# A decoder layer on one core: the triangular inverses by subtracting from later columns, transposed on chip, and the first expert's weights split earlier

**Profiler page.** The page is one execution under the profiler, slowest core; times in us unless marked ns, Lnnn a source line. Parts: engine busy times, 40 slices in busy tenths (PEclk is TensorE's granted clock), DMA queues, the critical chain, the costliest instruction groups (busy, mean ns, idle before and its releaser), DMA issues.

```text
span 1039.1 us, 15122 instructions
## 1 busy us (share of the span) xinstructions
PE 862.5 (83%) x5676; PEld 666.4 (64%) x5676; DVE 539.4 (52%) x942; ACT 336.0 (32%) x538; POOL 211.9 (20%) x301
## 2 busy tenths in 40 slices
PE   5977668831689998899744799999999999999995
PEld 2544334531456555565324688998989999999985
DVE  4686538990225444444547875264264742228371
ACT  3340003400123223332334673153153621126361
POOL 0313170000401220122123042122132321112221
PEclk9997889955568879878966899999999999999998
DMA  5716669107845465663047986055065641018360
GB/s 188 248 51 194 203 155 373 65 0 200 249 138 135 142 189 150 192 198 100 25 156 245 298 304 237 30 185 199 30 203 173 231 155 34 30 30 267 120 211 23
DMA packets 97507, 165.12 MB, mean 159 GB/s; under 512 B 33455, under 2 KB 66223, under 8 KB 97323
## 3 DMA queue, kind: packets, MB, share of 16 engines
q1 hardware_dynamic: 90650, 149.33, 45.5%
q0 software_dynamic: 5936, 14.95, 4.6%
q10 hardware_dynamic: 864, 0.10, 0.1%
HBM read 130.09 MB, written 37.14 MB: 161 GB/s over the span
## 4 chain that ended last, share of the span: by engine, by line
PE 53%; DVE 20%; DMA 13%; issue 5%; ACT 5%; SPq 2%; POOLq 0%; POOL 0%; DVEq 0%; ACTq 0%
PE PS L508 49%; DMA ST<-in_GU 6%; DVE TU L1060 3%; DVE GWL L1204 3%; DVE MI L1064 3%; DMA AB<-Ad 3%; ACT GWH L922 2%; DVE BB L1033 2%; SPq L288 1%; PE PS L750 1%; DVE kT L1006 1%; PE PS L684 1%; DVE BC L1160 1%; ACT TR L870 1%; DMA al<-in_alpha 1%
## 5 line engine op out<-in xcount | busy, mean ns | idle before, releaser
L508 PE MATMUL PS<-GWH,XTH 128*128 128x384 f32 (+1 forms) x576 | 192.2, 334 | 7.4 <-DVE XTL L1199 5.5
L508 PE MATMUL PS<-GWH,XTL 128*128 128x384 f32 (+1 forms) x576 | 188.1, 327 | 0.0
L508 PE MATMUL PS<-GWL,XTH 128*128 128x384 f32 (+1 forms) x576 | 187.7, 326 | 0.0
L508 PEld LDWEIGHTS PS<-GWH,XTH 128*128 128x128 f32 x576 | 111.0, 193 | 11.2 <-issue 10.8
L508 PEld LDWEIGHTS PS<-GWL,XTH 128*128 128x128 f32 x576 | 111.2, 193 | 0.4
L1204 DVE TENSOR_TENSOR GWL<-ST,GWH 128x1536 fp32r<-128x1536 f32 (+1 forms) x64 | 102.1, 1624 | 17.7 <-ACT GWH L922 17.2
L508 PEld LDWEIGHTS PS<-GWH,XTL 128*128 128x128 f32 x576 | 110.6, 192 | 0.0
L1216 DVE TENSOR_TENSOR HH<-HH,PS 128x384 f32<-128x384 f32 x72 | 37.3, 518 | 126.1 <-ACT HH L929 125.0
L922 ACT ACTIVATE GWH<-ST 128x1536 fp32r<-128x1536 f32 (+1 forms) x64 | 86.9, 1380 | 24.4 <-DMA ST<-in_GU 24.2
L929 ACT ACTIVATE HH<-PS 128x384 f32<-128x384 f32 x72 | 33.3, 462 | 186.1 <-PE PS L508 180.4
L508 PE MATMUL PS<-DWH,HTH 128*128 128x512 f32 x198 | 81.3, 411 | 2.4 <-DVE HTL L1209 2.3
(11 more groups left out here) (213 smaller groups left out, 1403.6 us busy)
## 6 DMA issues: line engine op xcount, KB each, us to landing
ST<-in_GU SPq DMA_DIRECT2D x48, 768.0 KB, 6.6
ST<-in_DN SPq DMA_DIRECT2D x24, 768.0 KB, 6.1
XGd<-ZR SPq DMA_DIRECT2D x38, 390.0 KB, 9.7
CT<-in_ctxT SPq DMA_DIRECT2D x8, 1444.0 KB, 11.4
CN<-in_ctx SPq DMA_DIRECT2D x8, 1280.0 KB
ST<-in_GU SPq DMA_DIRECT2D x16, 512.0 KB, 5.4
AB<-Ad SPq DMA_DIRECT2D x8, 625.0 KB
Ed<-EB SPq DMA_DIRECT2D x8, 625.0 KB
```

Of the source, the lines that this page charges most:

```text
L508: return pe.matmul(o, l, r, start=start, stop=stop)
```

**Timings so far.**

| what | value |
|---|---|
| median of 3 runs | 1037.66 us (1036.63 to 1042.9) |
| the profiled execution: own time, span | 1040.74 us, 1039.1 us |
| busy PE, DVE, ACT, POOL | 862.5, 539.4, 336.0, 211.9 us |

**Computes.**

```python
# 1. gated delta rule with 16 heads of 32, on layernorm(x)
q, k = l2norm(conv_silu(silu(x @ Wq.T + bq))), l2norm(conv_silu(silu(x @ Wk.T + bk)))
v = conv_silu(silu(x @ Wv.T + bv))
a, b = sigmoid(x @ Wa.T + ba), sigmoid(x @ Wb.T + bb)
S = a * S - a * b * outer(S @ k, k) + b * outer(v, k)       # for each token in turn
o = q @ S;  x = x + o @ Wo.T + bo
# 2. cross attention of layernorm(x) to 722 context rows, with a mask
x = x + softmax(q @ ctx.T * scale + mask * NEG) @ ctx
# 3. mixture of 8 experts, top 2, on rmsnorm(layernorm(x)), hidden size 1408
x = x + y + alpha * sum(combine[e] * ((silu(y @ G[e].T) * (y @ U[e].T)) @ Dn[e].T))    # y = layernorm(x)
```

**Patch.** The inverse is held with its rows first, as `MI[pair, s, a]`. Once column r is final, its products with the block's row r are subtracted from all later columns: for columns up to 31 on VectorE, for the last four columns of the third block on GpSimd. TensorE transposes each `MI[:, s, :]` and ScalarE copies it to `MT` for all batches; the store to and the reload from memory are gone. The scans run in place in three buffers. The last quarter of the queries' convolution, their squares and norms move into the first step of the third phase. Couplings are stored and loaded only in the parts that are used. Some buffers of the third phase are single instead of double. The loads of the first expert's weights start once the last batch is solved, and five of its twelve pieces are split inside the last two steps; the first expert's other pieces follow in changed order.

```diff
@@ VectorE: the inverse @@
-            for s in range(1, LAST):
-                n0 = 0 if s < 32 else NB - 1
-                ...
-                last = tt(upper[0], upper[1], upper[2], ALU.mult)
-                if lower:
-                    last = tt(lower[0], lower[1], lower[2], ALU.mult)
-                own(last)
-                last = dve.tensor_reduce(upper[3], upper[0], AX_X, ALU.add, negate=True)
-                if lower:
-                    last = dve.tensor_reduce(lower[3], lower[0], AX_X, ALU.add, negate=True)
-                own(last)
+            for r in range(31):
+                m, w = 31 - r, r + 1
+                t = TU[:, 0:NB * m * w].rearrange("p (i s a) -> p i s a", i=NB, s=m)
+                col = MI[:, r, 0:96].rearrange("p (i a) -> p i a", i=NB)[:, :, 0:w].unsqueeze(2).broadcast_to([P, NB, m, w])
+                target = MI[:, r + 1:32, 0:96].rearrange("p s (i a) -> p i s a", i=NB)[:, :, :, 0:w]
+                own(tt(t, col, DG[:, :, r, r + 1:32].unsqueeze(3).broadcast_to([P, NB, m, w]), ALU.mult))
+                tt(target, target, t, ALU.subtract).then_inc(S("mi_col"), 1)
+                dve.wait_ge(S("mi_col"), r + 1)
@@ GpSimd: the last columns @@
+            tap_matrices(tap_mats[1], 1)
+            for r in range(LAST - 1):
+                if r:
+                    pool.wait_ge(S("mi_col"), min(r, 31))
+                ...
+                own(pool.tensor_tensor(t, MI[:, r, a0:a0 + r + 1].unsqueeze(1).broadcast_to([P, LAST - s0, r + 1]),
+                                       DG[:, NB - 1, r, s0:LAST].unsqueeze(2).broadcast_to([P, LAST - s0, r + 1]), ALU.mult))
+                pool.tensor_tensor(target, target, t, ALU.subtract).then_inc(S("mi_tail"), 1)
+                pool.wait_ge(S("mi_tail"), r + 1)
@@ TensorE and ScalarE: the transposes @@
+            for n in range(MT_STEPS):
+                ...
+                    last = pe.transpose(PS[4 + n % 2][0:T, (s % 4) * P:(s % 4 + 1) * P], MI[:, s, :], ident[:])
+                last.then_inc(S("mt_pe"), 1)
+                act.activation(MT[:, :, 4 * n:4 * n + 4].rearrange("t b s -> t s b"),
+                               PS[4 + n % 2][0:T, :].rearrange("t (s b) -> t s b", s=4), ACT.Copy).then_inc(S("mt_ev"), 1)
@@ TensorE: the first step @@
+                if t == 0:
+                    convolve(1, PBq, PS[4:8], [KC - 1], [0])
...
+                if t == 0:
+                    convolve(1, PBq, PS[4:8], [KC - 1], [1])
...
+                if t == 0:
+                    query_norms()
+                    pe.wait_ge(S("wo_in"), 16)
@@ SyncE @@
-            decay_rows(0)
-            decay_rows(1)
+            for b in range(NE):
+                decay_rows(b)
...
-                sp.dma_start(Ed[b], EB[p][:]).then_inc(S(f"ed_out{p}"), 16)
-                if b + 2 < B:
-                    decay_rows(b + 2)
+                sp.dma_start(Ed[b], EB[b % NE][:].rearrange("r (h t) -> r h t", h=H)).then_inc(S(f"ed_out{b % NE}"), 16)
                 sp.wait_ge(S("bb_done"), b + 1)
-                sp.dma_start(Bd[b], BB[p][:]).then_inc(S(f"bd_out{p}"), 16)
+                for i, s0, w in BLK:
+                    sp.dma_start(Bd[b, s0:s0 + w, H * s0:], BB[p][s0:s0 + w, H * s0:]).then_inc(S(f"bd_out{p}"), 16)
                 if b:
-                    diagonal_blocks(b - 1)
+                    diagonal_blocks(b - 1, BLK)
+                if b + NE < B:
+                    sp.wait_ge(S(f"ed_out{b % NE}"), 16 * (b // NE + 1))
+                    decay_rows(b + NE)
...
-            sp.wait_ge(S("xn_all"), B)
+            sp.wait_ge(S("wo_pe"), B)
+            sp.wait_ge(S("wm_done"), WM_STEPS * B)
+            sp.wait_ge(S("ot_ev"), B)
@@ ScalarE and VectorE: the first expert's weights (EARLY = 5) @@
+                if t == B:
+                    act.wait_ge(S("wo_pe"), B)
+                    weights_high(0, 0)
+                    weights_high(0, 1)
+                if t == B + 1:
+                    for n in range(2, EARLY):
+                        weights_high(0, n)
...
+                if t == B:
+                    weights_low(0, 0)
+                    weights_low(0, 1)
+            for n in range(2, EARLY):
+                weights_low(0, n)
```

More of the change, by code:

```diff
@@ L56, in decoder_layer @@
     LAST = BLK[NB - 1][2]
-    CUT = 16
+    NE = 3
+    MT_STEPS = LAST // 4
+    CPL = H * (BLK[1][2] + BLK[2][2])
     S2H = S2 // 2
@@ L152, in decoder_layer @@
         after_b = cur[0]
+        EB = [place(cur, f"EB{p}", [T, H * T]) for p in range(NE)]
+        DI = [place(cur, f"DI{p}", [T, H, T]) for p in (0, 1)]
+        BB = [place(cur, f"BB{p}", [T, H * T]) for p in (0, 1)]
+        after_c = cur[0]
+        Wk = place(cur, "Wk", [P, KC, D])
+        gT = place(cur, "gT", [32, B, T])
+        Wab = place(cur, "Wab", [P, KC, 32])
+        cur = [after_c]
+        MI = place(cur, "MI", [P, LAST, T])
+        DG = place(cur, "DG", [P, NB, LAST, LAST])
+        at_k = cur[0]
         kT = place(cur, "kT", [P, KC, B, T])
-        vT = at("vT", [P, KC, B, T], after_b)
+        vT = at("vT", [P, KC, B, T], at_k)
+        SQq = at("SQq", [P, KC, B, T], cur[0])
         xT = place(cur, "xT", [P, KC, B, T])
         Wq = place(cur, "Wq", [P, KC, D])
+        CWv = at("CWv", [P, KC, TAPS, P], cur[0])
         Wv = place(cur, "Wv", [P, KC, D])
@@ L167, in decoder_layer @@
         PBq = at("PBq", [P, KC, B, TP], later_phases - size([T, B, XW]))
[L168 to L185, removed]
-        cur = [after_b]
+        cur = [after_b]
+        MT = place(cur, "MT", [T, B * H, LAST])
+        BC = [place(cur, f"BC{p}", [BLK[-1][1], CPL]) for p in (0, 1)]
+        EE = [place(cur, f"EE{p}", [T, H, T]) for p in (0, 1)]
+        CWq = at("CWq", [P, KC - 1, TAPS, P], cur[0] - size([T, H * T]))
+        CWl = at("CWl", [P, TAPS, P], later_phases - size([P, TAPS, P]))
+        tap_mats = [[CWv[:, c] for c in range(KC)], [CWq[:, c] for c in range(KC - 1)] + [CWl[:]]]
+        assert size([P, KC - 1, TAPS, P]) <= size([T, H * T])
+        RR = place(cur, "RR", [T, D])
+        TU = at("TU", [P, NB * 16 * 16], after_c - size([P, NB * 16 * 16]))
+        solved = cur[0]
+        UU = [place(cur, f"UU{p}", [T, D]) for p in (0, 1)]
+        TR = [place(cur, f"TR{p}", [P, KC, T]) for p in (0, 1)]
+        NT = place(cur, "NT", [P, KC, T])
+        YN = [place(cur, f"YN{p}", [T, D]) for p in (0, 1)]
+        CT = [place(cur, "CT0", [P, KC, S2])]
+        MN = [place(cur, "MN0", [T, S2])]
+        PR = place(cur, "PR", [T, S2])
+        PT = place(cur, "PT", [P, len(S2T), T])
+        CN = [place(cur, "CN0", [P, len(S2T), D])]
+        CT.append(place(cur, "CT1", [P, KC, S2]))
+        MN.append(place(cur, "MN1", [T, S2]))
+        CN.append(place(cur, "CN1", [P, len(S2T), D]))
         bo_b = place(cur, "bo_b", [T, D])
@@ L190, in decoder_layer @@
         Wr = place(cur, "Wr", [P, KC, E])
[L191 to L204, removed]
-        cur = [later_phases]
-        GWH = place(cur, "GWH", [P, KC, 2 * HID], F32R)
-        GWL = place(cur, "GWL", [P, KC, 2 * HID], F32R)
+        cur = [later_phases]
+        ST = [place(cur, f"ST{n}", [P, 4 * 384]) for n in range(SLOTS)]
+        GWH, GWL = [], []
+        for c, (o, w) in enumerate(CH):
+            for half in (0, 1):
+                GWH.append(place(cur, f"GWH{2 * c + half}", [P, KC, w], F32R))
+                GWL.append(place(cur, f"GWL{2 * c + half}", [P, KC, w], F32R))
+                if 2 * c + half < EARLY:
+                    assert cur[0] <= solved
         DWH = place(cur, "DWH", [P, HC, D], F32R)
         DWL = place(cur, "DWL", [P, HC, D], F32R)
-        ST = [place(cur, f"ST{n}", [P, 4 * 384]) for n in range(SLOTS)]
         XG = place(cur, "XG", [P, XW])
@@ L247, in decoder_layer, with coupling_cols, diag_block @@
         Ad = dram("Ad", [B, H, T])
-        Md = dram("Md", [B * H, NB, LAST, LAST])
         XGd = dram("XGd", [ROWS, XW])
         out_rows = out.rearrange("b t d -> (b t) d")
+        def coupling_cols(rows, i):
+            at_i = H * (BLK[i][1] - BLK[1][1])
+            return rows[:, at_i:at_i + H * BLK[i][2]].rearrange("r (h s) -> r h s", h=H)
+        def diag_block(b, i, s0, w):
+            return diag_cols(Bd[b], i)[s0:s0 + w].rearrange("r h s -> h r s")
         def diag_cols(rows, i):
@@ L277, in decay_rows, with diagonal_blocks @@
             def decay_rows(b):
-                sp.dma_start(AB[b % 2][:], Ad[b].rearrange("h t -> (h t)").partition_broadcast(T)).then_inc(S(f"ab_in{b % 2}"), 16)
-            decay_rows(0)
-            decay_rows(1)
+                sp.dma_start(EB[b % NE][:], Ad[b].rearrange("h t -> (h t)").partition_broadcast(T)).then_inc(S(f"ab_in{b % NE}"), 16)
+            for b in range(NE):
+                decay_rows(b)
             zero_rows(range(Z_EARLY))
[L284 to L288, removed]
+            def diagonal_blocks(b, blocks):
+                sp.wait_ge(S(f"bd_out{b % 2}"), 16 * NB * (b // 2 + 1))
```

(165 more changed lines are left out.)

121 lines of the change are left out of this document (42 added, 79 removed).

**Outcome.** New time over old: 0.9681, so faster.

The changed kernel takes 1005.77 us (median of 4 runs, 1003.38 to 1006.99) against 1037.49 us before: ratio 0.9681, 95% interval 0.9643 to 0.9718, faster by 31.7 us. The profiled execution took 1005.65 us, its span is 1003.9 us (before: 1040.74 and 1039.1 us).

What follows compares the result with a forecast made beforehand. The path was taken as the VectorE inverse, its store and reload, the steps per batch and the expert weights' loads, in sequence. Gains of 46 - 13 + 2 + 9 = 44 us gave 993 us, range 971 to 1014.

Steps and rivals of the forecast that it cites:

- The inverse on VectorE: Third phase's triangular-block inverse: 31 steps of two VectorE operations, 44 us, 46 with handoffs, ending near 203 us.
- GpSimd's end: Inverse: GpSimd's 70 small operations cost at most 0.61 us each, start near 167 us and end near 210.
- The strongest way to be slower: Inverse: VectorE and GpSimd each take twice as long on one tile, first solve near 258, 1042 us; slower 0.02.
- The store and reload: Between inverse and first solve: both gone; with the new inverse, first solve near 214 instead of 260.6, 46 us earlier.
- The decay stage: Decay stage before the inverse: third buffer buys little, as loads still wait for an earlier batch's products; 2 us gained.
- What moved into the first step: First batch's step: query norms (10.8 us of TensorE) and a convolution's last quarter, together about 13 us given back.
- The early weights: Before the experts: five pieces loaded earlier gain at most 14 us, less VectorE work inside the last steps: 9 us.
- the forecast 44 us: Whole kernel: total gain forecast, 46 - 13 + 2 + 9 = 44 us.
- the misread first solve: Third phase: first solve matmul of the kernel before taken at 260.6 us, 103 us after the blocks landed at 157.2.

**Why the prediction was right, and which terms were off.**

The prediction was 993 us with a range of 971 to 1014; the kernel takes 1005.8 us, faster as forecast. The main cause is that the first solve of the third phase starts at 209.0 us instead of 246.8 us, in three parts: the diagonal blocks land 9.0 us earlier, the inverse takes 59.2 instead of 77.7 us, and 1.6 instead of 11.9 us lie between it and the first solve. The first batch's step, from its first solve to the first attention scores of the second step, gives 6.3 us back. No run put the old inverse back: its 18.5 us are read from the two traces, where VectorE's work on it fell from 76.7 to 45.2 us by its line groups.

**The inverse on VectorE was sized well.** The prediction took 44 us of work and 46 us with handoffs from the size of each operation; it was 45.2 us busy, 47 us in time.

**GpSimd's end was right by luck.** GpSimd works on the last four columns of the third block while VectorE does the others. Its end was put at about 210 us, 43 us after a start at 167 us, with operations of at most 0.61 us; it came at 207.3 us, 48 us after a start at 159.5 us. From the blocks' landing to the end of the inverse that is 59.2 us where 53 were forecast, and only the blocks' landing 9.0 us earlier made up for it. Operations took up to 0.93 us and 0.60 us in the mean, but none needs that: begun after VectorE's columns, the same 70 operations took 21.4 instead of 42.2 us, each at most 0.46 us. The strongest way to be slower was that both engines take twice as long side by side; half of it happened, since GpSimd doubled and VectorE did not change. GpSimd ended 11.6 us after VectorE mostly because it started 11 us after it: with the convolution's tap matrices, which it made first, made on ScalarE, it ended 3.9 us after VectorE, the first solve came 8.5 us earlier and the kernel took 995.4 us.

**The store and reload were sized from the wrong line.** The prediction took the matmul at 260.6 us for the first solve and forecast 46 us up to there. It was the second block's solve. The first one was at 246.8 us, and 6.6 us between the two were VectorE's wait for a scalar's load, issued behind many others, which the change issues earlier. Up to the first solve 37.8 us were gained, the decay stage's 9.0 us included. With a store and reload put back alone the kernel took 1018.9 us, 13.1 us more.

**The decay stage was worth more.** The prediction gave its third buffer 2 us, since a load would still wait for an earlier batch's products and the next products stand behind its scan. They do, but the waits shrank: VectorE's idle time ahead of the scans fell from 23.6 to 14.1 us (the fourth batch's scan waited 7.0 us before and 0.9 us now), and the blocks land 9.0 us earlier. With the rows loaded two batches ahead instead of three, and at another place in SyncE's order, they landed 11.0 us later, and the kernel took 1015.6 us; how much of that is the third buffer's alone isn't shown.

**What moved into the first step was sized nearly right.** About 13 us were forecast for the query norms and the last quarter of the queries' convolution in the first batch's step. The step grew from 40.3 to 46.6 us only, since the waits for the scalar (6.6 us) and for the couplings (1.8 us) went out of it: 46.6 less 31.9 is 14.7 us. Five runs that left the step alone took 43.6 to 46.3 us for it, so 14.7 us is the upper end. With the norms and the last quarter of the convolution put back ahead of the transposes the step took 30.0 us and the kernel 990.9 us, 14.9 us less: a cost of the change, and of where it put them.

**The early weights failed as a term.** The first expert's loads and splits ahead of the experts were given 9 us: at most 14 us for five pieces, brought down for 3.5 us of VectorE's work. In the profiled executions the stretch from the second step to the end fell from 752.0 to 748.4 us, and with the early loads and splits put back it took 752.4 us: about 4 us. That kernel took 1007.5 us, which the intervals don't tell from the changed kernel's 1005.8 us; in its profiled execution the stretches ahead of the second step, where the edit changes nothing, were 4.4 us shorter. What the prediction left out is where the splits stand. The 3.5 us are what two of the five take on VectorE; the other three took 5.1 us there while GpSimd scatters the last rows: the scatter took 5.57 us instead of 1.00 us, the first expert's rows were loaded 13.5 us after the scatter's start instead of 5.4 us, and ScalarE waited 7.4 us for them with pieces ready.

So of the forecast 44 us, 31.7 us came by the medians (35.2 us between the two profiled executions, of which that of the kernel before ran 3.3 us above its median). Up to the second step the forecast was 35 us and the traces show 31.5; behind it, 9 us and 3.7. That the first of these came so near is luck in part: the misread first solve (13.8 us too late, of which the change did take 8.4 us of waits away) and the longer inverse (6.4 us) stood against the earlier landing of the blocks (7.0 us more than forecast).

**What to carry to other kernels.**

Read which work a line of the chain is before taking it as the start of a stage: here the one shown was held by a load of 4 bytes per partition, issued behind many others, which the change issues earlier. Work taken off a stretch where the engine has room and put into a dependent step was paid nearly in full here (put back, the kernel took 14.9 us less); look first whether the engine has room where the work was. When VectorE gets two-input work, look what GpSimd does at that time, its transfers included.

**What the runs showed of the hardware.**

GpSimd's two-input operations on 36 elements per partition of a tile in SBUF took 0.91 us beside VectorE's two-input operations of 0.94 to 0.96 us and 0.24 to 0.25 us alone; alone, all 70 took 0.20 to 0.46 us. VectorE's 768-element form took 957 ns either way. An indirect scatter issued by GpSimd took 5.57 us while VectorE subtracted three pieces of 128x1536 elements, 3.90 us beside two, and 1.00 us without; both of the slow ones ended 0.9 us after VectorE's last piece. The Trainium skill, on the page "SBUF — State Buffer", section "SBUF: two separate sides", tells of transfers issued by GpSimd that starve while VectorE works in a two-port mode, because GpSimd can't write their descriptors. The runs here show slow scatters beside a two-input subtraction, at both scatters that met one, in the changed kernel and in the five runs that keep its early splits of the first expert's weights.
